# Loads of rows for the second half of the heads moved ahead of a store in the DMA queue, and one transpose job moved one place later

### Which function is being tuned?

```python
h = _layernorm(x) * (1 + ca) + sa
# attention: 16 heads of 8 dimensions
logits = q @ k.T * scale + incidence * weights * bias_scale   # weights: decay ** distance, past only
# read_lines, write_lines: normalised exterior products (6 numbers a head) of two projections of h
incidence = einsum('bqhp,bkhp->bhqk', read_lines, J_write)
attn = softmax(where(causal, logits, -inf)) @ v
x = x + ga * (attn @ w_out.T + b_out)
h = _layernorm(x) * (1 + cb) + sb
# experts: top 2 of 8 by h @ Wg, softmax of the two logits as weights
y_e = (silu(h @ W1[e]) * (h @ W2[e])) @ W3[e]
x = x + gb * sum_e(y_e * weight_e)
```

### Which lines change?

The four loads for heads 8 to 15 (`load_dims` and `load_decayed` with `half` 1) were the first entries of an iteration, behind the dimension store that ended the preceding one. They now stand in the preceding iteration, in front of that store. The job `back` (transposes of the second normalised rows back to row order) of step 6 goes from place 0, ahead of `prescores`, to place 1, behind `prescores` and behind the job `max0`. No other code changes.

```diff
-    (6, 0, "back", -2, 1), (6, 1, "max0", 1, 0),
+    (6, 1, "max0", 1, 0), (6, 1, "back", -2, 1),
...
                 def body(b, par):
-                    if live(b + 1):
-                        load_dims(b + 1, 1 - par, 1)
-                        load_decayed(b + 1, 1 - par, 1)
                     if live(b):
                         load_peaks(b, par, 1)
                     if live(b + 1):
...
                         load_decayed(b + 2, par, 0)
                     if live(b + 1):
                         load_lines(b + 1, 1)
+                    if live(b + 2):
+                        load_dims(b + 2, par, 1)
+                        load_decayed(b + 2, par, 1)
                     if live(b + 3):
                         store_dims(b + 3)
```

### What did one profiled run look like?

The page is one execution under the profiler, slowest core; times in us unless marked ns, Lnnn a source line. Parts: engine busy times, 40 slices in busy tenths (PEclk is TensorE's granted clock), DMA queues, the critical chain, the costliest instruction groups (busy, mean ns, idle before and its releaser), DMA issues. The chain is left out here.

```text
span 1102.7 us, 30500 instructions
## 1 busy us (share of the span) xinstructions
PE 917.4 (83%) x9281; PEld 719.1 (65%) x9281; DVE 812.4 (74%) x2127; ACT 716.0 (65%) x1580; POOL 782.5 (71%) x1320
## 2 busy tenths in 40 slices
PE   2437998989989899799998888898862899999967
PEld 2325676767767677677776666676641788888842
DVE  7576788888888888778887777788856455665536
ACT  2345788878788787778877777787661555555520
POOL 8345678788888888878887777788345466666644
PEclk9866999999999999989999999899995899999978
DMA  7346666656676556655566755566411353333349
GB/s 190 115 124 171 154 165 163 167 145 164 166 168 168 141 162 166 172 146 148 157 162 155 188 136 137 134 155 176 127 48 48 90 167 87 95 93 91 87 149 340
DMA packets 233852, 160.37 MB, mean 145 GB/s; under 512 B 57376, under 2 KB 220512, under 8 KB 233568
## 3 DMA queue, kind: packets, MB, share of 16 engines
q1 hardware_dynamic: 222416, 133.77, 46.5%
q0 software_dynamic: 8448, 17.45, 5.2%
q10 hardware_dynamic: 2832, 7.20, 1.7%
HBM read 81.38 MB, written 76.19 MB: 143 GB/s over the span
## 5 line engine op out<-in xcount | busy, mean ns | idle before, releaser
L929 DVE TENSOR_REDUCE peak<-pre 128x6 f32<-128x768 f32 x256 | 243.9, 953 | 56.5 <-PE pre L771 53.6
L1165 ACT ACTIVATE PT<-sc 128x768 f32<-128x768 f32 x256 | 205.3, 802 | 45.3 <-PE sc L758 42.7
L960 DVE TENSOR_TENSOR sc<-sc,decay 128x512 f32<-128x512 f32 x256 | 177.0, 692 | 46.8 <-PE sc L742 41.4
L1648 POOL DMA_INDIRECT yab<-y_out,xt x136 | 131.4, 967 | 81.7 <-issue 63.4
L1370 POOL DMA_INDIRECT xg<-stage,slot_i x128 | 130.8, 1022 | 63.2 <-issue 45.2
L755 PE MATMUL sc<-queries,KT 87*128 87x128 bf16 x512 | 101.8, 224 | 64.9 <-DMA queries<-peakT 57.3
L771 PE MATMUL pre<-causal,identb 128*128 128x256 bf16 x512 | 145.5, 284 | 0.0
L770 PE MATMUL pre<-KT,queries 84*128 84x256 bf16 x512 | 144.5, 282 | 0.0
L769 PE MATMUL pre<-KT,queries 84*128 84x128 bf16 x512 | 116.9, 228 | 9.8 <-DVE peak L929 6.3
L1602 DVE TENSOR_TENSOR hid<-silu,up 128x256 f32<-128x256 f32 x136 | 57.3, 421 | 81.3 <-ACT silu L1556 81.3
L755 PEld LDWEIGHTS sc<-queries,KT 87*128 87x128 bf16 x512 | 51.4, 100 | 92.3 <-issue 76.7
(11 more groups left out here) (275 smaller groups left out, 2648.5 us busy)
## 6 DMA issues: line engine op xcount, KB each, us to landing
line_rows<-line_part SPq DMA_DIRECT2D x64, 216.0 KB
dim_rows<-dim_part SPq DMA_DIRECT2D x64, 192.0 KB, 2.1
KT<-dim_rows SPq DMA_DIRECT2D x64, 192.0 KB
queries<-dim_rows SPq DMA_DIRECT2D x64, 192.0 KB
line_rows<-line_part SPq DMA_DIRECT2D x64, 144.0 KB
KI<-line_rows SPq DMA_DIRECT2D x64, 144.0 KB
QI<-line_rows SPq DMA_DIRECT2D x64, 144.0 KB
xt<-xg SPq DMA_DIRECT2D x136, 65.0 KB, 1.9
```

What stands on the lines that cost most here:

```text
L929: nc.vector.reduce_max(peak[half][:, i:i + 2, 0:3], pre[:, :, 0:3 * P].rearrange("p n (g k) -> p n g k", g=3), AX.X)\
L960: nc.vector.tensor_tensor(seeded(p), seeded(p), decay[:, 2 * p:2 * p + 2, :].unsqueeze(2).broadcast_to([P, 2, NT, P]), ALU.mult).then_inc( ...
L1165: nc.scalar.activation(PT[p % 4][:], sc[:, window], ACT.Exp).then_inc(exped.sem, 1)
L1648: nc.gpsimd.indirect_dma_start(yab, bass.IndirectOffsetOnAxis(xt[r][:, D:D + 1].bitcast(i32), 0), y_out[r % 8][:], None).then_inc(y_sent[r ...
```

### How long did it take before?

| what | value |
|---|---|
| median of the runs | 1104.91 us |
| the profiled execution | 1104.48 us, span 1102.7 us |
| granted TensorE clock, mean of the core | 0.934 |
| TensorE matmul busy | 917.4 us (83%) |
| VectorE busy | 812.4 us (74%) |
| GpSimd busy | 782.5 us (71%) |
| ScalarE busy | 716.0 us (65%) |
| first entry of the dimension store, two successive iterations | 342.51 us and 364.67 us |

### What did the forecast say?

The prediction took TensorE to set the pace in the attention part. It counted 42 us for the peaks' load plus 5 us for the transpose job, less 6 us for GpSimd: 41 us less, 1064 us, range 1042 to 1088.

### Faster or slower?

New time over old: 0.9706, so faster.

The changed kernel takes 1075.73 us (median of 4 runs, 1074.44 to 1078.37) where the kernel before takes 1107.34 us (median of 4): the ratio is 0.9706, 95% interval 0.964 to 0.9771, about 32 us less. The profiled execution took 1076.4 us, with a span of 1074.5 us and a mean granted clock of 0.947; before, the span was 1102.7 us. The difference of the spans, 28.2 us, is what the traces have to explain. The kernel before varies more from run to run than the changed one: beside the experiments its median was 1103.62 us (19 runs, 1096.85 to 1118.48) for some and 1107.97 us (7 runs) for others, so their times are compared with the changed kernel's more safely than their ratios. Two of those 19 runs were slow ones and stand outside the ratios.

What follows compares the result with a forecast made beforehand.

Steps and rivals of the forecast that it cites:

- The late load: Attention part, step 4: TensorE waits 57.3 us over 32 iterations for the second half's row peaks, queued behind four loads.
- The store need not start later: SyncE's queue: the four loads take at most 2.13 us and fit the 3.07 us gap before the dimension store.
- TensorE sets the pace: Attention part: TensorE was taken to set the pace, with one large wait each iteration, 1.8 us, for the row peaks.
- The main term: Step 4, load of the peaks: issued 1.0 us earlier, data up to another 1 us sooner; counted 1.3 us an iteration, 42 us.
- The second term: Transpose job: TensorE's wait for VectorE ahead of it, 15 us in all, goes; only 0.15 us each counted, 5 us.
- The deduction of 6 us for GpSimd: Attention part: as iterations shrink, some gain turns into waits for GpSimd or VectorE; 6 us taken off.

### Why was the prediction right, and where it was wrong?

The kernel got faster by 2.9% (ratio 0.9706, interval 0.964 to 0.9771; 1107.34 to 1075.73 us), and the forecast of 1064 us with a range of 1042 to 1088 held it. The forecast gain was 41 us, the measured one 32. The direction and the cause of the late load were right; the premise on what sets the pace was wrong, and it mis-sized the sum. What the gain consists of is GpSimd's wait: TensorE stood for row peaks whose load was late, VectorE's results came late behind it, and GpSimd, which sets the pace, waited for them for 21.6 us in 490 us. With the load in time that wait is gone, and the same stretch of 21 iterations is 20.9 us shorter.

- **The late load, right.** The prediction said that the load of the second half's row peaks is late because four loads stand ahead of it in SyncE's queue, and that moving them away takes TensorE's wait for it, 57.3 us in all. The wait fell to 0.3 us. With the four loads moved and nothing else the kernel took 1076.95 us (ratio 0.9777, interval 0.9741 to 0.9812). With the loads left behind the store and only the load of the peaks put ahead of them it took 1078.24 us (0.9752, 0.969 to 0.9815). So it is the order of these loads that was paid for, not where in the iteration the four run. The load had been issued 0.53 to 2.55 us after the peaks were ready, and is now issued 0.1 us after.
- **"The store need not start later", right.** The four loads run in the queue's gap ahead of the store of the dimension operands, and the store starts 0.10 us after GpSimd has finished its input.
- **"TensorE sets the pace", wrong, and the step that failed.** GpSimd does. With four matmuls done twice, 0.86 us more of TensorE work an iteration, the changed kernel stayed at 22.2 us an iteration (1080.74 us in all). The kernel before took 1103.54 us with them (ratio 0.9993), but there 20.3 us of the added work went into the wait for the peaks, so that run does not tell the two engines apart. With one of four outer products left out on GpSimd, the iteration fell from 22.20 to 21.41 us, by the same 0.79 us that GpSimd's busy time fell, and the changed kernel to 1054.09 us. VectorE, as busy as GpSimd, waited for TensorE for about 1.7 us in each iteration of both. For the kernel before it is the trace that says so: its 21 iterations in the middle of the loop took 22.1 to 22.5 us each plus what GpSimd waited for VectorE. After the change GpSimd waits for another engine only three times in 22 iterations, and TensorE's own largest wait, some 0.8 us an iteration, leads back through ScalarE to GpSimd.
- **The main term, 1.3 us an iteration or 42 us, mis-sized.** More of the wait went than counted, nearly all 57 us, but about half of it had been free. In iterations before in which TensorE waited for at most 1.9 us, GpSimd filled the time and the iteration took 22.5 us on average, against 22.25 after: 0.25 us gained each. The gain sits in seven of 21 iterations with waits of 2.3 to 3.9 us, which took 24.7 us each: 17.4 of the 20.9 us gained in those 21. A mean wait of 1.8 us hid this; its spread should have been read. Its two parts were the earlier issue, counted as 1.0 us from one iteration (1.46 us is the mean over 21), and the data not queueing behind the four loads, up to 1 us: from issue to TensorE's start it took 2.4 to 4.7 us before, and 2.6 to 3.1 us in the few waits that were left with the four loads moved alone or put behind the peaks.
- **What made those iterations so long was not forecast.** In the longest iteration TensorE stood for 3.85 us, its granted clock fell to 1.2 GHz and came back about 5 us after it had work again, and GpSimd ran dry; that iteration took 26.24 us. One with a wait of 3.10 us and the clock at 2.4 GHz throughout took 23.83 us. GpSimd waited for VectorE for 4.1 us in the first and 1.7 us in the second, which is the whole 2.4 us between them. How much of that is the clock and how much the 0.75 us longer stand was not separated by an experiment. Iterations with nearly the same stand give a hint: with 1.56 and 1.64 us and the clock at 2.4 GHz they took 22.48 and 22.37 us, with 1.63 us and a fallen clock (mean 0.93) 22.87 us.
- **The second term, 5 us for the moved transpose job, wrong.** Moved alone it gave nothing: 1104.88 us, ratio 1.0013 (0.998 to 1.0047). Its 0.48 us of wait for VectorE came with the late peaks and vanished with the loads moved alone; and TensorE was not the engine to save it on.
- **The deduction of 6 us for GpSimd, right in kind and too small.** It was named as a limit that takes part of the gain, when it was the limit.

### What carries over to other kernels?

In an in-order DMA queue, put the small load that an engine will wait for ahead of the big ones that have slack; here one load put ahead of four was worth 2.5%. Before pricing a wait, find the engine that waits for nobody: GpSimd at 87% busy (19.3 of 22.2 us, the rest gaps between its own instructions, 1.2 us of them ahead of its scatters) set the pace while TensorE at 92% and VectorE at 88% did not. And read a wait's spread, not its mean: short ones were absorbed, the long ones were paid, with more on top.

### What did the runs show of the hardware that was not expected?

In a stand of 3.85 us, in the kernel before, TensorE's granted clock halved, and it stayed down for about 5 us of work after it, in an engine that is busy for nine tenths of the time around it. It also fell in two iterations with stands of only 1.63 and 1.83 us (mean clock 0.93), and not in one with 3.10 us, so the length of a stand alone did not decide it. In those two, with stands until 420.01 and 491.5 us, the clock was still 1.00 when TensorE started again and fell only 1.3 to 1.5 us later, while TensorE was busy. In the changed kernel the scatters that GpSimd issues cost it about 1.0 us of busy time each, four in an iteration, and 26.8 us more of gaps ahead of 77 of them in 490 us, 1.2 us an iteration: over a fifth of the 22.2 us that set the pace.
